# Reordered starts and tail in a two-layer gated network, and layer-norm row statistics in two VectorE operations

## The edit

VectorE keeps two of the four operations of a row's statistics, bn_stats and bn_aggr. The addition of epsilon becomes an operation on GpSimd, and the negated mean is gone: the normalisation subtracts the mean, and the convolution's offset multiplies by -1. Around this, work is reordered. At the start, the fold of D into the taps and the store of the folded taps leave ScalarE's list and the head of VectorE's. In the attention's loop, ScalarE copies ahead of the softmax and takes three more weight chunks (`sign_b`), and the quantised rows of tile 2 are prepared there beside those of 0 and 1. In the fourth part the first hidden product of tiles 1 and 2 moves ahead of the last steps of the tile before; the down products of the last four tiles come after all up chunks; and the last store is issued by SyncE.

```diff
 # statistics
 def ln_sums(dve, stage, n):
     bn_stats ...
-    dve.wait_ge(s_ln[stage], 4 * n + 1)
+    dve.wait_ge(s_ln[stage], 2 * n + 1)
     bn_aggr ...
-    dve.wait_ge(s_ln[stage], 4 * n + 2)
-    nc.vector.tensor_scalar(ln_ve[:, stage, n:n + 1], ln_ag[:, stage, n, 1:2], LN_EPS, None, ALU.add)
-    nc.vector.tensor_scalar(ln_nm[:, stage, n:n + 1], ln_ag[:, stage, n, 0:1], -1.0, None, ALU.mult)
 def ln_root(pool, stage, n):
-    pool.wait_ge(s_ln[stage], 4 * n + 4)
+    pool.wait_ge(s_ln[stage], 2 * n + 2)
+    nc.gpsimd.tensor_scalar(ln_ve[:, stage, n:n + 1], ln_ag[:, stage, n, 1:2], LN_EPS, 1.0, ALU.add, ALU.mult)
+    pool.wait_ge(s_rs[stage], 2 * n + 1)
     power ...
 def ln_norm(pool, stage, n, dst, s_done):
-    nc.gpsimd.tensor_scalar(dst, x_sb[:, n, :], ln_nm[...], ln_rs[...], ALU.add, ALU.mult)
+    nc.gpsimd.tensor_scalar(dst, x_sb[:, n, :], ln_ag[:, stage, n, 0:1], ln_rs[...], ALU.subtract, ALU.mult)
 def conv_offset(n):
-    nc.gpsimd.tensor_tensor(ln_off[:, n:n + 1], ln_nm[...], ln_rs[...], ALU.mult)
+    nc.gpsimd.tensor_scalar(ln_off[:, n:n + 1], ln_ag[:, 0, n, 0:1], ln_rs[...], -1.0, ALU.mult, ALU.mult)
 # the start: SyncE
     load_x(3)
+    sp.wait_ge(s_dadd, 1)
+    sp.dma_start(kpad[:, :], kp_sb).then_inc(s_kpad, 16)
 # the start: ScalarE
-    act.dma_start(kp_sb, taps_in).then_inc(s_kin, 16)
     act.dma_start(d_first ...)
+    act.dma_start(kp_sb, taps_in).then_inc(s_kin, 16)
     act.dma_start(d_sb ...)
-    act.wait_ge(s_dadd, 1)
-    act.dma_start(kpad[:, :], kp_sb).then_inc(s_kpad, 16)
     square(0)
...
-    act.wait_ge(s_kpad, 16)
     for n in range(NT):
+        if n == 2:
+            act.wait_ge(s_kpad, 16)
 # the start: VectorE
-    dve.wait_ge(s_dk, 16)
-    dve.wait_ge(s_kin, 16)
-    nc.vector.tensor_tensor(kp_sb[:, P - 1:P], kp_sb[:, P - 1:P], d_sb[:, :], ALU.add).then_inc(s_dadd, 1)
     fold_first_d(0)
     for n in range(3):
         ln_sums(dve, 0, n)
+        if n == 0:
+            dve.wait_ge(s_dk, 16)
+            dve.wait_ge(s_kin, 16)
+            nc.vector.tensor_tensor(kp_sb[:, P - 1:P], kp_sb[:, P - 1:P], d_sb[:, :], ALU.add).then_inc(s_dadd, 1)
 # the convolution's loop: VectorE
+    products(n, 1)
     if n >= NT - 4:
         a_stats(n + 4 - NT)
-    products(n, 1)
 # the attention's loop: ScalarE
-    a_round_h(NT - 1)
     c_copy_x(0)
     c_copy_x(1)
+    a_round_h(NT - 1)
     for i in range(NT):
-        softmax(i)
         if i >= 1:
             copy_p(i - 1)
-        if 2 <= i + 1 < NT:
+        if 1 <= i < NT - 1:
             c_copy_x(i + 1)
+        softmax(i)
+        if 9 <= i < 11:
+            fb_round_x(i - 9)
         if 11 <= i < 13:
-            fb_round_x(i - 11)
-        if 13 <= i < 15:
-            fb_high_x(i - 13)
-        if 3 <= i < 13:
+            fb_high_x(i - 11)
+        if i == 14:
+            fb_round_x(2)
+        if i >= 3:
             sign_b(i + 3)
 # the attention's loop: VectorE
+        if 8 <= i < 10:
+            fb_scale_x(i - 8)
         if 10 <= i < 12:
-            fb_scale_x(i - 10)
+            fb_deq_x(i - 10)
         if 12 <= i < 14:
-            fb_deq_x(i - 12)
-        if 14 <= i < 16:
-            fb_low_x(i - 14)
+            fb_low_x(i - 12)
+        if i == 13:
+            fb_scale_x(2)
+        if i == 15:
+            fb_deq_x(2)
 # the attention's loop: GpSimd
-    b_norm(0) at i == 6, b_norm(1) at i == 8, b_norm(2) and b_norm(3) after the loop
+    b_norm(0) at i == 6, b_norm(1) at i == 7, b_norm(2) at i == 10, b_norm(3) at i == 11
 # the fourth part: SyncE
-    for j in range(13, 2 * PERW):
+    for j in range(13, 2 * PERW + 1):
         load_b(j)
     fb_turn_x(0)
-    load_b(2 * PERW)
+    load_b(2 * PERW + 1)
     fb_turn_x(1)
-    for j in range(2 * PERW + 1, NBC):
+    for j in range(2 * PERW + 2, NBC):
         load_b(j)
+    fb_turn_x(2)
     for n in range(NT):
-        if 1 <= n < NT - 1:
+        if 2 <= n < NT - 1:
             fb_turn_x(n + 1)
...
+    sp.wait_ge(g_r, NT)
+    sp.dma_start(out_t[(NT - 1) % B * HALVES + (NT - 1) // B], x_sb[:, NT - 1, :]).then_inc(f_st[1], 16)
 # the fourth part: TensorE
-        if n >= 2:
+        if 2 <= n < NT - 2:
             b_down(n - 2)
-    b_down(NT - 2)
-    b_down(NT - 1)
+    for n in range(NT - 4, NT):
+        b_down(n)
 # the fourth part: ScalarE
     for n in range(NT):
         for c in range(NCB):
-            fb_silu(n, c)
-            if n < 2:
-                sign_b(2 * PERW + NCB * n + c)
-            if c == 2 and 1 <= n < NT - 1:
+            if c > 0 or n not in (1, 2):
+                fb_silu(n, c)
+            if NT + 3 + NCB * n + c < NBC:
+                sign_b(NT + 3 + NCB * n + c)
+            if n == 0 and c == 0:
+                fb_high_x(2)
+            if c == 2 and 2 <= n < NT - 1:
                 fb_round_x(n + 1)
                 fb_high_x(n + 1)
         for half in range(2):
             round_h(n, half)
+        if n < 2:
+            fb_silu(n + 1, 0)
         for g in range(4):
             high_h(n, g)
 # the fourth part: VectorE
     for n in range(NT):
-        fb_product(n, 0)
+        if n not in (1, 2):
+            fb_product(n, 0)
-        if n >= 3:
+        if 3 <= n < NT - 1:
             b_residual(n - 3)
         fb_product(n, 1)
+        if n == 0:
+            fb_low_x(2)
-        if 1 <= n < NT - 1:
+        if 2 <= n < NT - 1:
             fb_scale_x(n + 1)
             fb_up_scales(n + 1)
         fb_product(n, 2)
-        if 1 <= n < NT - 1:
+        if 2 <= n < NT - 1:
             fb_deq_x(n + 1)
             fb_low_x(n + 1)
         fb_product(n, 3)
         scale_h(n)
         for half in range(2):
             deq_h(n, half)
+        if n < 2:
+            fb_product(n + 1, 0)
+        if n == NT - 1:
+            b_residual(NT - 4)
         for g in range(4):
             low_h(n, g)
```

More of the change, by code:

```diff
@@ L73, in flamingo_two_layers @@
         ln_ve = sb("ln_ve", [P, 4, NT])
-        ln_nm = sb("ln_nm", [P, 4, NT])
         ln_rs = sb("ln_rs", [P, 4, NT])
@@ L277, in ln_sums @@
             nc.vector.bn_stats(ln_bn[:, stage, n % 2, :], x_sb[:, n, :]).then_inc(s_ln[stage], 1)
-            dve.wait_ge(s_ln[stage], 4 * n + 1)
+            dve.wait_ge(s_ln[stage], 2 * n + 1)
             nc.vector.bn_aggr(ln_ag[:, stage, n, :], ln_bn[:, stage, n % 2, :]).then_inc(s_ln[stage], 1)
-            dve.wait_ge(s_ln[stage], 4 * n + 2)
[L281 to L284, removed]
         def ln_root(pool, stage, n):
-            pool.wait_ge(s_ln[stage], 4 * n + 4)
+            pool.wait_ge(s_ln[stage], 2 * n + 2)
+            nc.gpsimd.tensor_scalar(ln_ve[:, stage, n:n + 1], ln_ag[:, stage, n, 1:2], LN_EPS, 1.0, ALU.add, ALU.mult
+                                    ).then_inc(s_rs[stage], 1)
+            pool.wait_ge(s_rs[stage], 2 * n + 1)
             nc.gpsimd.tensor_tensor(ln_rs[:, stage, n:n + 1], ln_ve[:, stage, n:n + 1], neg_half[:, :], ALU.pow
@@ L291, in ln_norm @@
         def ln_norm(pool, stage, n, dst, s_done):
-            pool.wait_ge(s_rs[stage], n + 1)
-            nc.gpsimd.tensor_scalar(dst, x_sb[:, n, :], ln_nm[:, stage, n:n + 1], ln_rs[:, stage, n:n + 1],
-                                    ALU.add, ALU.mult).then_inc(s_done, 1)
+            pool.wait_ge(s_rs[stage], 2 * n + 2)
+            nc.gpsimd.tensor_scalar(dst, x_sb[:, n, :], ln_ag[:, stage, n, 0:1], ln_rs[:, stage, n:n + 1],
+                                    ALU.subtract, ALU.mult).then_inc(s_done, 1)
         def spread(row, groups):
@@ L471, in _ @@
                         fb_turn_hidden(n, half)
+                sp.wait_ge(g_r, NT)
+                sp.dma_start(out_t[(NT - 1) % B * HALVES + (NT - 1) // B], x_sb[:, NT - 1, :]
+                             ).then_inc(f_st[1], 16)
             @block.gpsimd
@@ L488, in conv_offset @@
                 def conv_offset(n):
-                    pool.wait_ge(s_rs[0], n + 1)
-                    nc.gpsimd.tensor_tensor(ln_off[:, n:n + 1], ln_nm[:, 0, n:n + 1], ln_rs[:, 0, n:n + 1], ALU.mult
-                                            ).then_inc(s_off, 1)
+                    pool.wait_ge(s_rs[0], 2 * n + 2)
+                    nc.gpsimd.tensor_scalar(ln_off[:, n:n + 1], ln_ag[:, 0, n, 0:1], ln_rs[:, 0, n:n + 1], -1.0,
+                                            ALU.mult, ALU.mult).then_inc(s_off, 1)
                 def finish_heads(n, hh):
@@ L590, in _ @@
                         c_norm(i + 2)
[L591 to L597, removed]
+                    if 6 <= i < 8:
+                        b_norm(i - 6)
+                    if 10 <= i < 12:
+                        b_norm(i - 8)
+                for n in range(NT - 1):
                     if n + 4 < NT:
@@ L602, in _ @@
                 for k in range(2):
-                    pool.wait_ge(g_st[k], 16 * (NT // 2))
+                    pool.wait_ge(g_st[k], 16 * (NT // 2 - k))
+                pool.wait_ge(f_st[1], 16 * (B + 1))
             @block.tensor
@@ L997, in _ @@
                         sign_b((t - 5) // 2)
```

(28 more changed lines are left out.)

## The program it belongs to

```python
def _layernorm(x, eps=1e-05):
    return (x - mean(x)) / sqrt(var(x) + eps)          # per row of 512

x = x + tanh(g_xattn[0]) * _L0_xattn(ctx, ctx, _layernorm(x), ssm_kernel, D, 8)
x = x + tanh(g_ffn[0])   * _L0_ffn(_layernorm(x), w1, w2, w3)     # ternary weights, 8-bit rows, hidden 1408
x = x + tanh(g_xattn[1]) * _L1_xattn(_layernorm(x), ctx, mask)    # softmax(x ctx^T / sqrt(512)) ctx
x = x + tanh(g_ffn[1])   * _L1_ffn(_layernorm(x), w1, w2, w3)     # sign weights, groups of 64, hidden 2048

# _L0_xattn: per head of 8, kv[i,j] = k[i] * v[j] along L
#   out[j] = sum_i (causal_conv(kv[i,j], ssm_kernel) + D * kv[i,j]) * q[i]
# _L1_ffn:   h = silu(q(x) @ sign(w1).T * s1) * (q(x) @ sign(w2).T * s2);  q(h) @ sign(w3).T * s3
```

## The kernel as it stood

| | |
|---|---|
| device time, median of 3 runs | 749.51 us (749.49 to 751.46) |
| the profiled execution | 750.83 us, its span 749.0 us |
| busy in the span | TensorE (PE) 697.8 us, VectorE (DVE) 619.6, ScalarE (ACT) 372.3, GpSimd (POOL) 246.0 |
| the convolution and first feed-forward part, 18.7 to 260 us | PE busy 231.0 of 241.3 us, DVE 228.8, POOL 166.7 |
| the change from third to fourth part, 387 to 440 us | PE busy 41.9 of 53.0 us, granted clock 0.87 |
| the fourth part, 480 to 734 us | PE busy 254.0 of 254.0 us, DVE 212.8 |
| the end, 734 to 749 us | PE busy 7.9 of 15.0 us |

### Profiler output for the unedited kernel

How to read it: one execution, slowest core, us unless ns; L and a number is a source line. 1 busy time by engine, 2 the same in 40 slices (tenths; PEclk the granted TensorE clock), 3 DMA queues, 4 the chain that set the end, 5 groups by cost and what they waited for, 6 DMA issues and landing times.

```text
span 749.0 us, 9463 instructions
## 1 busy us (share of the span) xinstructions
PE 697.8 (93%) x3150; PEld 386.4 (52%) x3162; DVE 619.6 (83%) x1222; ACT 372.3 (50%) x541; POOL 246.0 (33%) x299
## 2 busy tenths in 40 slices
PE   4999999998899899798989679999999999999996
PEld 3777777776344344465554234444444444444442
DVE  2999899999999997567985788888888889888862
ACT  2355885371565676546746753444334443344420
POOL 5578777886545442324220001001111111100000
PEclk9999999999999999899999879999999999999999
DMA  7563363320257759789314453323433333322234
GB/s 275 189 243 117 126 241 105 113 78 15 63 114 164 153 130 202 192 279 357 120 47 124 114 97 69 58 66 76 85 85 84 85 71 85 75 60 63 70 72 98
DMA packets 140224, 90.97 MB, mean 121 GB/s; under 512 B 118992, under 2 KB 118992, under 8 KB 140176
## 3 DMA queue, kind: packets, MB, share of 16 engines
q1 hardware_dynamic: 138320, 86.01, 43.6%
q0 software_dynamic: 1280, 4.20, 2.1%
q10 hardware_dynamic: 576, 0.17, 0.1%
HBM read 53.04 MB, written 8.47 MB: 82 GB/s over the span
## 4 chain that ended last, share of the span: by engine, by line
PE 62%; DVE 23%; DMA 4%; ACT 4%; issue 4%; SPq 2%; POOL 1%; ACTq 0%; POOLq 0%; DVEq 0%
PE psum L761 28%; PE psum L625 15%; PE psum L778 12%; DVE phase_space L1112 3%; DVE a_scalars L1118 3%; PE psum L722 3%; DVE ln_bn L277 2%; PE psum L744 1%; SPq L458 1%; DMA phase_space<-phase_space 1%; DMA phase_space<-in_L_weights 1%; DVE phase_space L1062 1%; DVE a_scalars L1092 1%; DVE a_scalars L1099 1%; DVE x_sb L1130 1%
## 5 line engine op out<-in xcount | busy, mean ns | idle before, releaser
L761 PE MATMUL psum<-phase_space 128*128 128x512 f16 x1024 | 228.4, 384 | 11.1 <-DMA phase_space<-phase_space 8.4
L625 PE MATMUL psum<-phase_space 128*128 128x288 f32 x640 | 162.8, 410 | 12.7 <-ACT phase_space L858 10.5
L761 PEld LDWEIGHTS psum<-phase_space 128*128 128x128 f16 x1024 | 101.0, 99 | 136.9 <-DMA phase_space<-phase_space 9.7
L625 PEld LDWEIGHTS psum<-phase_space 128*128 128x128 f32 x640 | 119.9, 192 | 44.5 <-issue 11.7
L778 PE MATMUL psum<-phase_space 128*128 128x512 f16 x512 | 113.1, 379 | 1.9 <-DMA phase_space<-phase_space 1.9
L601 POOL DMA_DIRECT2D out<-x_sb x16 | 9.4, 587 | 292.4 <-DVE x_sb L1244 292.4
L1022 ACT ACTIVATE phase_space<-psum,b_scalars 128x512 f32<-128x512 f32 x64 | 43.6, 682 | 89.0 <-PE psum L761 86.4
L688 PE MATMUL psum<-phase_space 128*128 128x512 bf16 (+1 forms) x377 | 80.0, 361 | 5.4 <-DVE phase_space L1112 3.4
L778 PEld LDWEIGHTS psum<-phase_space 128*128 128x128 f16 x512 | 49.9, 98 | 62.8 <-DVE x_sb L1244 1.8
L1211 DVE SCALAR_TENSOR_TENSOR phase_space<-psum,b_scalars,phase_space 128x512 f32<-128x512 f32 x64 | 47.8, 748 | 38.3 <-ACT phase_space L1022 38.3
L1028 ACT ACTIVATE phase_space<-phase_space,magic 128x1024 f32<-128x1024 f32 x32 | 36.5, 1148 | 82.7 <-DVE phase_space L1223 82.7
(11 more groups left out here) (111 smaller groups left out, 1009.6 us busy)
## 6 DMA issues: line engine op xcount, KB each, us to landing
phase_space<-in_L_weights SPq DMA_DIRECT2D x24, 512.0 KB, 4.0
phase_space<-in_L_weights SPq DMA_DIRECT2D x12, 704.0 KB, 6.7
phase_space<-kpad SPq DMA_DIRECT2D x14, 512.0 KB, 4.1
phase_space<-in_context_heads SPq DMA_DIRECT2D x16, 384.0 KB, 4.8
x_sb<-in_x_tiles SPq DMA_DIRECT2D x16, 256.0 KB, 4.8
phase_space<-in_context_turned SPq DMA_DIRECT2D x8, 512.0 KB, 5.9
x_between<-x_sb SPq DMA_DIRECT2D x16, 256.0 KB
x_sb<-x_between SPq DMA_DIRECT2D x16, 256.0 KB, 6.3
```

The source lines that it names most:

```text
L625: last = nc.tensor.matmul(at(bank(4 * hh + lo), 0, [[64, B], [1, NP]]), toep[n % 2][:, hh, (lo - li) * P:(lo - li + 1) * P], kv[n % 2][:, ...
L761: last = nc.tensor.matmul(bank(2 * (m % 3) + w), fb_qT[n % 2][:, kk % 2, kk // 2, :], b_wT[w][:, kk // 2, c * 512:(c + 1) * 512], start=(k ...
```

## Measured

New time over old: 0.9753, so faster.

The changed kernel takes 731.99 us (median; 729.39 to 732.51) beside 749.50 us before: ratio 0.9753, 95% interval 0.9725 to 0.9781, or 17.5 us less. The profiled execution took 732.03 us, its span is 730.2 us.

The account below looks back on a forecast made before the run. It took TensorE to bound the convolution until about 141 us, VectorE from there to 312, and TensorE the steady part. Terms 2.3 + 4 + 11 + 2 + 2, about 21 us less, gave 728 us, range 718 to 739.

Parts of the forecast that it names:

- the start: Kernel start: with D's fold out of the way TensorE begins near 8 us instead of 10.48, about 2.3 us less.
- VectorE's light load: About 141 to 312 us, VectorE bound: two small operations, 21 times, save 6.2 us at most; counted as 4 us.
- the attention: Attention stage: taken as 2 us better, from VectorE's lighter load.
- the change to the fourth part: Attention to fourth part: tile 2 prepared in the attention's loop removes TensorE's waits and a late hidden product, 11 us back.
- the end: Last down products: three after the last up chunk (720.82 us) and the last end at 741.5, not 743.73; 2 us less.
- GpSimd's longer chain is hidden: Normalisation on GpSimd: the added epsilon, then the power, cost nothing, as tiles are normalised ahead of use.
- The steady part: Fourth part's steady stretch: TensorE is full, so nothing changes.
- The rival: Attention's loop: three added weight chunks on ScalarE wait for loads, hold softmax and copies; 757 us, chance of slower 0.03.

## Afterwards

### Why the prediction was right in the total, and wrong in two of its steps and several sizes

The kernel became 17.5 us faster (749.5 to 732.0 us), where 21 us were forecast and 728 us with a range of 718 to 739. The main cause is the change from the attention to the second feed-forward part, the fourth part. From its first up product to its first down product TensorE took 60.4 us before and 46.2 after, and preparing tile 2's quantised rows in the attention's loop is most of that: with this move and tile 2's early hidden product undone, the changed kernel took 740.3 us instead of 732.0. The reorders without the new statistics took 733.4 us.

By the profiled executions, 18.8 us apart, the five terms of the forecast (2.3 for the start, 4 for VectorE's light load, 2 for the attention, 11 for the change to the fourth part, 2 for the end) came to 1.1, 1.9, 3.5, 14.2 and -1.9 us. That the total lies within 4 us of the forecast is in part luck: two terms gave 4.7 us more than forecast and three gave 7.2 us less.

1. *The start, 2.3 us less.* The cause was right: the squares no longer wait behind the fold of D. The size was not. TensorE began at 8.79 us (10.48 before), not near 8, since the Toeplitz block's fold waited for its DMA until 7.25 us. The first 14 products then took 5.66 us instead of 5.05, for a reason that stays open, and after the first group only 1.1 us was left, as the chains of both kernels show:

```profile
15.97 1.72 PE psum L625 x6
```

```profile
14.89 1.71 PE psum L627 x6
```

2. *VectorE's light load, 4 us less between 141 and 312 us.* The mechanism was right: a tile of the first feed-forward part comes every 7.07 us instead of 7.34, about the 0.30 us of the two operations taken away. These are the starts of VectorE's hidden-row maximum, before and after:

```profile
219.18 1.63 DVE a_scalars L1118
...
226.52 1.63 DVE a_scalars L1118
```

```profile
241.49 1.63 DVE a_scalars L1125
...
248.56 1.63 DVE a_scalars L1125
...
255.63 1.63 DVE a_scalars L1125
```

   Alone, the new statistics took the kernel to 743.5 us, 6.2 us less, and TensorE reached the attention's first scores 5.8 us earlier. Together with the reorders they brought nothing that could be told from zero (733.4 and 732.0 us, intervals that overlap): the first scores came 3.0 us earlier, of which 1.1 was the start's, as the end of the convolution took the rest back (step 3).

3. *GpSimd's longer chain is hidden, as tiles are normalised ahead.* This step failed. It counted the epsilon and the power, and passed over the normalisation itself, which went from add and multiply to subtract and multiply: 766 ns became 2108, 64 us more in 48 instructions. With the mean's sign turned first and added from the same address it took 798 ns, and the kernel 726.0 us. So the form cost 6.0 us. The Trainium skill, "GPSIMD Engine Reference", section "Performance versus the Vector engine", states 769 ns measured for 512 elements in a tight loop as the best case; the trace's 766 ns agrees for the add form, and the subtract form's 2108 ns is far from that case.

   The second place where GpSimd came onto the path is the swap at the end of the convolution, which the prediction did not price. There the statistics of the next part now stand behind VectorE's second product. GpSimd has a normalisation ahead of the pairs that TensorE needs, before as after; with its statistics later, the pairs were later too. TensorE waited 4.0 us for them, the 20 products behind the second of these waits took 6.8 us instead of 5.1, and the convolution ended at 188.3 us, later than before (187.0) in spite of the earlier start. With this swap alone undone the wait fell to 0.8 us, the convolution ended at 183.5 us and the kernel took 724.7 us. So the swap cost 7.3 us.

   At this place the two parts of the change got into each other's way. The reorders alone gave 16.2 us and the statistics alone 6.2, but both only 17.5; the convolution ended 1.3 us earlier with the one, 2.0 with the other, and 1.3 later with both. It is the swap more than the slow form: TensorE waited 0.7 us for the pairs with the slow form and no reorder, and 2.9 with the reorders and the old form. The reorders without the swap and with the old statistics were not run, so that the 5 us are not parted further.

4. *The change to the fourth part, 11 us less.* Right in place and cause, sized low: 14.2 us. Between the first up and the first down product TensorE's waits fell from 10.5 to 0.7 us. Another 4.3 us the prediction passed over: behind these waits the products themselves had run slower. In the kernel before, 16 products behind a wait took 5.31 us instead of 3.62:

```profile
401.29 3.62 PE L761 MATMUL psum<-phase_space 128*128 128x512 f16 x16
405.16 13.99 PE L761 MATMUL psum<-phase_space 128*128 128x512 f16 x64 [0.25 <-DVE phase_space L1211]
...
421.61 5.31 PE L761 MATMUL psum<-phase_space 128*128 128x512 f16 x16 [2.46 <-DVE phase_space L1211]
```

   The 64 of tile 2, from 434.72 us on, came behind a wait of 7.79 us and took 16.59 us instead of 13.99. The mean granted clock was 0.72 from 420 to 434.7 us and 0.84 from 434.7 to 451.3. Over the longer stretch from 384 to 440 us it was 0.88 before and 1.00 after, with TensorE busy for 44.90 and 54.97 us; both rows of the windows' table (busy us and count of PE, weight loads, DVE, ACT, POOL, then the clock, DMA share and GB/s):

```profile
384.00:440.00 56.00, 44.90 (x176) 19.94 (x175) 41.00 (x90) 35.70 (x55) 0.77 (x1) 0.88 0.41 108
```

```profile
384.00:440.00 56.00, 54.97 (x248) 24.68 (x247) 45.01 (x85) 32.26 (x47) 0.00 (x0) 1.00 0.37 93
```

   The steady part, where nothing was to change, did not: a tile takes 20.72 us before and after.

5. *The end, 2 us less by the down products' order.* This step failed. It put three down products behind the old end of the last up chunks (720.82 us), which is the time of the new order only if tile 15's up chunks can start a down product's 6.9 us earlier. They cannot: without a down product in front of them they come before their turned rows, and TensorE waits 2.9 us, in all five kernels with the new order. From the end of the twelfth down product to TensorE's end it was 57.5 us before, 58.3 in four kernels with the new order, and 59.6 in the changed kernel, where the last up chunks ran at a mean granted clock of 0.91 and took 15.31 us instead of 13.99. With the old order put back the kernel took 729.0 us. The last store by SyncE gave 0.6 us: TensorE's end lies 4.7 us ahead of the span's end instead of 5.3, with the old order of the down products too.

6. *The attention, 2 us less.* Right in its sign: 78.4 to 74.9 us. VectorE's lighter load was given as the cause, and that is borne out: with the new statistics alone it took 75.9 us, with the reorders alone 77.3. With the mean added it was 71.2, so the slow normalisation held some 4 us back here.

The rival, that ScalarE's three more weight chunks would lengthen the attention, did not come about.

### What to carry to other kernels

Work that leaves a bound engine must be priced in the form in which the other engine will do it: on GpSimd, `(x - m) * r` took 2.1 us for a tile of 128 x 512 and `(x + (-m)) * r` 0.77, so that the sign is worth an operation of its own (0.20 us). Before an operation is put later on one engine, look at what stands behind its reader in another engine's list: a swap on VectorE made a normalisation on GpSimd late, and with it the products that TensorE waited for. A wait of TensorE can cost more than its length, as the products behind it may run at a lower clock: 2.6 us more behind a wait of 7.79 us here. A gap at a stage change is filled by preparing one more tile in the stage before; at the end, a reorder that hides one latency takes away the cover of another.

### What was not expected of the hardware

On GpSimd, subtract and multiply with two row scalars took 2.6 to 2.8 times as long as add and multiply (2108 ns against 798 with the mean at the same address and 766 at another, 128 x 512, float32).

VectorE's fold of the products (two inputs in SBUF, 128 x 512) took from 0.66 to 3.05 us. The two rows below are VectorE's, after; the long one began 0.25 us after GpSimd's first product of pairs (172.28 to 175.03 us) and ended 0.55 us after it. It is no single case: in the eight traces 38 folds began while that GpSimd product (128 x 1536) ran. They took 1.35 to 3.24 us, and every one of them ended 0.55 us after it, however early it had begun.

```profile
167.26 0.66 DVE L1084 TENSOR_TENSOR phase_space<-phase_space 128x512 f32<-128x512 f32 x1
...
172.53 3.05 DVE L1084 TENSOR_TENSOR phase_space<-phase_space 128x512 f32<-128x512 f32 x1
```

The Trainium skill, "GPSIMD Engine Reference", section "Key points", says that GpSimd shares its SBUF interfaces with VectorE and contends with VectorE instructions of two SBUF inputs; these rows agree, and no run here took that contention away.

Behind waits of TensorE of like length the clock fell in some executions and not in others: behind 2.9 us the 64 products of the last tile took 15.31 us in the changed kernel and 13.99 in four others.
